# A graph network's sorting stage, unrolled: the table in batches of eight columns, the scatter straight from the records, the projections in pieces

**Profiler page.** One profiled execution on the slowest core, in us unless ns is written; L12 is line 12 of the kernel. 1 busy time (PEld: TensorE's weight loads), 2 busy tenths in 40 slices (PEclk: granted clock), 3 DMA queues, 4 the chain that ended last, 5 costly groups with the idle time before them and its releaser, 6 DMA issues. The chain is left out here.

```text
span 4240.8 us, 46879 instructions
## 1 busy us (share of the span) xinstructions
PE 2606.2 (61%) x9048; PEld 1636.6 (39%) x9049; DVE 1718.6 (41%) x4076; ACT 1047.8 (25%) x2880; POOL 1910.2 (45%) x1900
## 2 busy tenths in 40 slices
PE   0121112866889998999797965554556555555398
PEld 0000001222555555555565643333333333333266
DVE  9500002556555555555132542222223322222479
ACT  0011112766555555555121310000001000000032
POOL 3877773000444444444110004666663566666520
PEclk9965555988999999999898987676666766677599
DMA  3111111113444444444422224333335333333521
GB/s 125 41 27 32 31 29 38 54 65 120 124 137 133 137 139 134 132 141 127 121 93 65 75 72 123 99 95 95 98 97 86 115 96 96 95 99 94 99 71 37
DMA packets 247793, 390.82 MB, mean 92 GB/s; under 512 B 82664, under 2 KB 169323, under 8 KB 246830
## 3 DMA queue, kind: packets, MB, share of 16 engines
q0 software_dynamic: 94976, 250.63, 21.9%
q1 hardware_dynamic: 129802, 110.65, 8.4%
q10 hardware_dynamic: 22948, 28.86, 2.2%
HBM read 308.20 MB, written 67.78 MB: 89 GB/s over the span
## 5 line engine op out<-in xcount | busy, mean ns | idle before, releaser
L1394 POOL DMA_INDIRECT nbr_yg<-y_d,nbr_idx x928 | 877.1, 945 | 458.7 <-issue 247.7
L1471 PE MATMUL nbr_sum<-nbr_yg,nbr_hot 128*128 128x258 f32 x1856 | 675.4, 516 | 636.9 <-issue 284.2
L1471 PEld LDWEIGHTS nbr_sum<-nbr_yg,nbr_hot 128*128 128x128 f32 x1856 | 443.4, 255 | 857.3 <-issue 540.6
L626 POOL DMA_INDIRECT qg<-q_d,rb x464 | 442.3, 953 | 531.3 <-DVE hb L730 429.9
L1433 DVE TENSOR_TENSOR nbr<-nbr_sum,nbr 128x258 f32 x464 | 197.7, 426 | 1017.5 <-remote 601.0
L299 POOL DMA_INDIRECT recs_d<-stage,stage_pos x416 | 452.6, 1088 | 178.2 <-issue 130.3
L492 PE MATMUL acc<-col_hot,lane_hot 128*128 128x464 f16 x832 | 245.1, 415 | 415.5 <-ACT lane_hot L325 266.5
L774 PE MATMUL p_sum<-hb,hot 128*128 128x512 f32 x928 | 456.2, 615 | 53.9 <-DVE deg_src L710 53.9
L325 ACT ACTIVATE lane_hot<-lane_one,val 128x128 f16<-128x128 f16 x832 | 255.8, 388 | 454.4 <-issue 247.8
L675 ACT ACTIVATE hb<-hb 128x512 f32<-128x512 f32 x464 | 288.9, 631 | 315.8 <-DVE hb L730 298.1
L730 DVE TENSOR_TENSOR hb<-p_h,qg 128x512 f32<-128x512 f32 x464 | 304.6, 687 | 98.0 <-PE p_h L765 81.6
(11 more groups left out here) (251 smaller groups left out, 3475.6 us busy)
## 6 DMA issues: line engine op xcount, KB each, us to landing
nbr_yg<-y_d,nbr_idx POOLq DMA_INDIRECT x928
recs_d<-fill SPq DMA_DIRECT2D x16, 493.0 KB, 14.6
rb<-recs_d SPq DMA_DIRECT2D x58, 136.0 KB
qg<-q_d,rb POOLq DMA_INDIRECT x464
stage<-recs SPq DMA_DIRECT2D x52, 136.0 KB
recs_d<-stage,stage_pos POOLq DMA_INDIRECT x416
q_d<-q_out ACTq DMA_DIRECT2D x25, 256.0 KB
p_d<-p_out ACTq DMA_DIRECT2D x25, 256.0 KB
```

The lines of the kernel that those rows point to most:

```text
L626: pool.indirect_dma_start(qg[r][:, :], None, S.q[:, :], bass.IndirectOffsetOnAxis(ap=rb[b][:, r // 2, at:at + 1].bitcast(U32), axis=0)).th ...
L1394: pool.indirect_dma_start(yg[t][:, 0:D], None, S.y[:, :], bass.IndirectOffsetOnAxis(ap=idx[b][:, r:r + 1], axis=0)).then_inc(s_gath[t], 16)
L1471: last_mm = pe.matmul(p_sum[q % SUMS][:, 0:W], hot[t // HB_T][:, t % HB_T, :], yg[t][:, :], start=(j == 0), stop=(j == 1))
```

**Starting point.**

| | before |
|---|---|
| median of 3 runs | 4248.64 us |
| profiled execution, own time | 4242.62 us |
| its span | 4240.8 us |
| TensorE, VectorE, ScalarE, GpSimd busy, share of the span | 61%, 41%, 25%, 45% |
| mean granted TensorE clock | 0.801 |
| last instruction of `stage_prepare` ends | 1032.7 us |

**Task.**

```python
x = x + gnn0(layernorm(x), edge_index, edge_attr)   # messages of 53125 edges, summed at the source node
x = x + ffn0(layernorm(x))                          # experts
x = x + gnn1(layernorm(x), edge_index)              # two layers of neighbour means
x = x + ffn1(layernorm(x))                          # best half of the tokens of each batch

# gnn0: x is (3125, 256), edges (2, 53125), edge features (53125, 16), hidden width 512
msg = concat([x[i_idx], x[j_idx], edge_features], -1)
h = relu(msg @ mW1 + mb1)
agg = segment_sum(h @ mW2 + mb2, i_idx, num_segments=3125)
```

**Modification.** The diff touches `stage_prepare` alone. The sum over the groups moves from a VectorE reduction to 25 matmuls with the identity. The scatter reads the records and their slots where they are, without staging, in 416 unrolled DMAs. GpSimd's subtraction is cut in eight parts, with a small gather behind it. The table is made in 52 batches of eight columns: one broadcast compare, eight column compares and one broadcast product for each, all on VectorE, then 16 matmuls. All loops are unrolled with constant addresses, and the projections are cut in nine pieces a chunk, one behind each batch. SyncE issues the transfers that ScalarE issued. Cut to its core:

```diff
 # sizes
-HB = 8
-UNROLL = HB
-TAB = EC // NT // UNROLL * UNROLL
-BATCH = 8
+TC = 8
+TBUF = 5
+PIECES = 2 * KD + CH
+PLEAD = 3
+APARTS = 8
 # buffers
-        lane, col = m.sb("lane", [P, EC]), m.sb("col", [P, EC])
-        val = m.sb("val", [P, 2, EC])
+        lane = m.sb("lane", [P, EC, 1], F16)
+        val = m.sb("val", [P, EC, 2, 1], F16)
-        lane_one = [m.sb(f"lane_one{b}", [P, P], F16) for b in range(HB)]
-        lane_hot = [m.sb(f"lane_hot{b}", [P, 2, P], F16) for b in range(HB)]
-        col_hot = [m.sb(f"col_hot{b}", [P, NCOL], F16) for b in range(HB)]
+        lane_one = [m.sb(f"lane_one{b}", [P, TC, 1, P], F16) for b in range(2)]
+        lane_hot = [m.sb(f"lane_hot{b}", [P, TC, 2, P], F16) for b in range(TBUF)]
+        col_hot = [m.sb(f"col_hot{b}", [P, TC, NCOL], F16) for b in range(TBUF)]
-        xc = m.sb("xc", [P, CH, D])
+        xc = [m.sb(f"xc{b}", [P, CH, D]) for b in range(2)]
+        place_sum = pq[0][0]
 # SyncE: no staging any more; it now issues the loads of x and the stores of xn, xnT, p and q
-                with sp.Fori(1, EC // (2 * BATCH)) as i:
-                    fill_stages(i)
...
 # GpSimd
-                pool.wait_ge(s_high, 1)
-                pool.tensor_tensor(recs[:, :, 2 + EDGE_DIM:REC], attr[:, :].rearrange("p (c w) -> p c w", w=EDGE_DIM),
-                                   recs[:, :, 2:2 + EDGE_DIM], ALU.subtract).then_inc(s_low, 1)
+                pool.wait_ge(s_members, 1)
+                for n in range(APARTS):
+                    part = slice(n * (EC // APARTS), (n + 1) * (EC // APARTS))
+                    pool.wait_ge(s_high, n + 1)
+                    pool.tensor_tensor(recs[:, part, 2 + EDGE_DIM:REC],
+                                       attr[:, :].rearrange("p (c w) -> p c w", w=EDGE_DIM)[:, part, :],
+                                       recs[:, part, 2:2 + EDGE_DIM], ALU.subtract).then_inc(s_low, 1)
+                pool.indirect_dma_start(first_rows[:, :], None, A.edge_attr[:, :],
+                                        bass.IndirectOffsetOnAxis(ap=C.part_i[:, 0:1].bitcast(U32), axis=0)
+                                        ).then_inc(s_first, 16)
...
-                with pool.Fori(0, EC // (2 * BATCH)) as i:
-                    for b in range(2):
-                        pool.wait_ge(s_stage[b], 32 * i + 32)
-                        pool.nop(nofuse=True)
-                        for j in range(BATCH):
-                            pool.indirect_dma_start(
-                                S.recs[:, :], bass.IndirectOffsetOnAxis(ap=stage_pos[b][:, j:j + 1], axis=0),
-                                stage[b][:, j, :], None).then_inc(s_scat[b], 16)
+                for c in range(EC):
+                    pool.indirect_dma_start(
+                        S.recs[:, :], bass.IndirectOffsetOnAxis(ap=slot_src[:, c:c + 1], axis=0),
+                        recs[:, c, :], None).then_inc(s_scat, 16)
 # ScalarE: the lane_hot products leave it; the copies out of PSUM stay, unrolled
-                def scaled(c, b):
-                    act.wait_ge(s_lane, c + 1)
-                    for k in range(2):
-                        act.activation(lane_hot[b][:, k, :], lane_one[b][:, :], ACT.Copy,
-                                       scale=val[:, k, bass.ds(c, 1)]).then_inc(s_scaled, 1)
...
 # VectorE: order
-                    step.link(dve.memset(ends[:, 0:1], 0.0))
-                    step.link(dve.tensor_copy(ends[:, 1:NT + 1], rank[:, :, EC - 1]))
-                    step.link(dve.tensor_tensor(cnt[:, :], ends[:, 1:NT + 1], ends[:, 0:NT], ALU.subtract))
+                    ends = rank[:, :, EC - 1]
+                    dve.tensor_tensor(cnt[:, 0:1], ends[:, 0:1], zero[:, :], ALU.add).then_inc(s_dve, 1)
+                    dve.tensor_tensor(cnt[:, 1:NT], ends[:, 1:NT], ends[:, 0:NT - 1], ALU.subtract).then_inc(s_dve, 1)
...
-                                                 in1=member[:, b, :], op0=ALU.add, op1=ALU.mult).then_inc(s_dve, 1)
-                    step.link(dve.tensor_reduce(pos[:, :], rank[:, :, :].rearrange("p b c -> p c b"), AX.X, ALU.add))
+                                                 in1=member[:, b, :], op0=ALU.add, op1=ALU.mult).then_inc(s_masked, 1)
+                    dve.wait_ge(s_pos, k + 1)
+                    step.link(dve.tensor_tensor(slot[:, :], place_sum[:, 0:EC], pad_pos[:, :], ALU.add))
 # VectorE: table
-                def hot(c, b):
-                    dve.wait_ge(s_hot_used, c + 1)
-                    dve.tensor_scalar(lane_one[b][:, :], C.iota_b[:, :], lane[:, bass.ds(c, 1)], None,
-                                      ALU.is_equal).then_inc(s_lane, 1)
-                    dve.tensor_scalar(col_hot[b][:, :], C.iota_h[:, :], col[:, bass.ds(c, 1)], None,
-                                      ALU.is_equal).then_inc(s_col, 1)
+                def hot(g):
+                    cols, b = slice(TC * g, TC * g + TC), g % TBUF
+                    if g >= TBUF:
+                        dve.wait_ge(s_hot_used, g - TBUF + 1)
+                    dve.tensor_tensor(lane_one[g % 2][:, :, :, :], iota.to_broadcast([P, TC, 1, P]),
+                                      lane[:, cols, :].rearrange("p c (a b) -> p c a b", a=1).to_broadcast([P, TC, 1, P]),
+                                      ALU.is_equal).then_inc(s_lane, 1)
+                    for j in range(TC):
+                        dve.tensor_scalar(col_hot[b][:, j, :], C.iota_h[:, :], col[:, TC * g + j:TC * g + j + 1], None,
+                                          ALU.is_equal).then_inc(s_dve, 1)
+                    step.n += TC
+                    dve.wait_ge(s_lane, g + 1)
+                    dve.tensor_tensor(lane_hot[b][:, :, :, :], lane_one[g % 2][:, :, :, :].to_broadcast([P, TC, 2, P]),
+                                      val[:, cols, :, :].to_broadcast([P, TC, 2, P]), ALU.mult).then_inc(s_hot, 1)
+
+                for g in range(EC // TC):
+                    if (g + 1) % PIECES == 1 and g // PIECES < NCH:
+                        normalize(g // PIECES)
+                    hot(g)
 # TensorE
+                    for b in range(NT):
+                        pe.wait_ge(s_masked, NT * k + b + 1)
+                        last = pe.matmul(place_sum[:, 0:EC], C.ident[:, :], rank[:, b, :], start=(b == 0), stop=(b == NT - 1))
+                    last.then_inc(s_pos, 1)
+                def place(g):
+                    b = g % TBUF
+                    pe.wait_ge(s_hot, g + 1)
+                    for j in range(TC):
+                        for k in range(2):
+                            last = pe.matmul(acc[k][:, 0:NCOL], lane_hot[b][:, j, k, :], col_hot[b][:, j, :], start=False,
+                                             stop=False)
+                    last.then_inc(s_hot_used, 1)
...
+                for g in range(EC // TC):
+                    place(g)
+                    if 0 <= g - PLEAD < PIECES * NCH:
+                        piece(g - PLEAD)
```

More of the change, by code:

```diff
@@ L192, in stage_prepare @@
         slot_dst = m.sb("slot_dst", [P, EC], I32)
-        lane, col = m.sb("lane", [P, EC]), m.sb("col", [P, EC])
-        val = m.sb("val", [P, 2, EC])
-        ends = m.sb("ends", [P, NT + 1])
+        odd = m.sb("odd", [P, EC])
+        col = m.sb("col", [P, EC])
+        lane = m.sb("lane", [P, EC, 1], F16)
+        val = m.sb("val", [P, EC, 2, 1], F16)
+        zero = m.sb("zero", [P, 1])
         cnt = m.sb("cnt", [P, NT])
+        before_own = m.sb("before_own", [P, NT])
         grp_i = m.sb("grp_i", [P, NT], I32)
@@ L207, in stage_prepare @@
         fill = m.sb("fill", [P, 29, REC])
-        stage = [m.sb(f"stage{b}", [P, BATCH, REC]) for b in range(2)]
-        stage_pos = [m.sb(f"stage_pos{b}", [P, BATCH], U32) for b in range(2)]
-        lane_one = [m.sb(f"lane_one{b}", [P, P], F16) for b in range(HB)]
-        lane_hot = [m.sb(f"lane_hot{b}", [P, 2, P], F16) for b in range(HB)]
-        col_hot = [m.sb(f"col_hot{b}", [P, NCOL], F16) for b in range(HB)]
-        member = m.sb("member", [P, NT, EC], BF16)
-        rank = m.sb("rank", [P, NT, EC])
+        first_rows = m.sb("first_rows", [P, EDGE_DIM])
+        with ExitStack() as sorting:
+            o = Mem(nc, sorting)
+            member = o.sb("member", [P, NT, EC], BF16)
+            rank = o.sb("rank", [P, NT, EC])
+        lane_one = [m.sb(f"lane_one{b}", [P, TC, 1, P], F16) for b in range(2)]
+        lane_hot = [m.sb(f"lane_hot{b}", [P, TC, 2, P], F16) for b in range(TBUF)]
+        col_hot = [m.sb(f"col_hot{b}", [P, TC, NCOL], F16) for b in range(TBUF)]
+        m.sb("spare", [P, (6 * NT * EC - 4 * TC * P - TBUF * TC * 2 * (2 * P + NCOL)) // 4])
         with ExitStack() as early:
             attr = Mem(nc, early).sb("attr", [P, EC * EDGE_DIM])
-        xc = m.sb("xc", [P, CH, D])
+        xc = [m.sb(f"xc{b}", [P, CH, D]) for b in range(2)]
         xnc = m.sb("xnc", [P, CH, D])
@@ L229, in stage_prepare @@
         pq = [[m.ps(f"pq{h}{b}", [P, HID]) for b in range(2)] for h in range(2)]
```

(197 more changed lines are left out.)

47 lines of the change are left out of this document (11 added, 36 removed).

**Forecast.** Scatter and table bound the changed stage: scatter to 643 us, about 110 us lost to VectorE, some 30 us tail, ending near 785 us; with about 3216 us untouched, 4001 us. Expected 4000 us, 8 in 10 between 3890 and 4120 us.

**Effect.** Change in run time: -5.2%.

The kernel after takes 4029.41 us (median of 6 runs, 3998.84 to 4048.46) against 4248.71 us before (6 runs). The ratio is 0.948, 95% interval 0.9457 to 0.9504: 219 us less. The profiled execution, 3998.84 us, is the shortest of the six, with a span of 3996.8 us. The next stage begins at 784.2 us of it, against 1033.2 us before. What follows takes 3212.6 us, against 3207.6 us before. So the whole difference lies in the stage that was changed.

A forecast was written before the change was run, and what follows sets the result against it.

The forecast's parts named there:

- The end is scatter, then table, and the gain is what the table can do under the scatter: Changed stage, ending at 1032.7 us: only 80 of 416 columns done by 706 us, the other 336 after it in 329 us.
- The scatter starts near 65 us: Scatter's first DMA, before at 94.5 us: the 17.5 us reduction and most of the 13.0 us stalled copy go.
- The scan holds one DMA again: Scatter's first DMA: held 20.8 us beside a VectorE scan, and will be again; scatter alone then ends at 643 us.
- Each batch still waits 5.6 us, so the table takes about 630 us and ends beside the scatter: Table: 52 batches need about 338 us of VectorE from near 125 us, with one 5.6 us wait each instead of eight.
- A third of VectorE's table time, 110 us, falls on GpSimd: Scatter beside the table: the two slow each other, so about 110 us of VectorE's table time is added on GpSimd.
- A tail of some 30 us: End of the changed stage: some 30 us allowed behind the scatter and table.
- The stage ends near 785 us: Changed stage: ends near 785 us, 248 us earlier than 1032.7 us, giving 4001 us for the kernel.
- The other side: each batch shuts GpSimd out for all its length: Scatter: 52 x 7.8 = 408 us added to 643 us, stage ends at 1051 us, time 4267 us; chance of slower 0.05.

**Why the prediction came out near, and where it was wrong.**

The kernel became 219 us faster because the destination table is now built underneath the scatter of the records, not behind it. The main cause is the rate of that scatter. With a DMA from GpSimd every 1.3 us or so, the table crawls: 80 of 416 columns in 524 us. With one every 1.9 to 2.4 us it runs at full speed. The change gets that spacing from VectorE's new batches, which hold DMAs up, above all from the two-input products that it moves to VectorE. Three measurements show it. The old kernel with nothing changed but a small clearing behind each DMA, one DMA in 2.07 us, built all 416 columns under the scatter in 402 us. The new kernel with its product moved back to ScalarE, and so a denser scatter, fell back into the crawl and went from 0.948 to 0.967 of the old time. With a product on VectorE that nobody reads added to that, it came to 0.936.

The books of the stage: the table used to end 353 us behind the scatter's last DMA (1032.7 - 679.2), and that is gone. The last DMA comes 96 us later (775.0 against 679.2), and the stage closes 9 us after it. That makes 248 us, and the stage ends 249 us earlier in the profiled execution.

- *The end is scatter, then table, and the gain is what the table can do under the scatter.* Right, and the larger part of the result.
- *The scatter starts near 65 us.* It started at 73.2 us. The copy and the reduction did go, but the sum by 25 matmuls ends 6 us behind VectorE, and eight small VectorE operations beside GpSimd's subtractions take 1.5 to 2.2 us each until 50 us.
- *The scan holds one DMA again.* Right: 21.36 us.
- *Each batch still waits 5.6 us, so the table takes about 630 us and ends beside the scatter.* This is the step that failed. I read the 5.6 us in front of each column's first compare as a wait that starts anew with each stretch of VectorE's work, so that batching would pay it once in eight columns. VectorE never waits in the new kernel; the table is done at 458.8 us, 330 us after its start. The wait hangs on the scatter's rate and not on how VectorE's work is cut up: with the old kernel's scatter slowed to a DMA in 2.07 us, its columns, made one by one as ever, took 0.97 us each. Writing out the old kernel's loops with constant addresses left the crawl as it was (ratio 1.0012). The Trainium skill, in "Runtime: NRT & Kernel Launch", section "Instruction fetch mechanics", says that a taken branch can force a stall for the fetch, and that kernels prefer full unrolling; that run does not bear it out as the cause here.
- *A third of VectorE's table time, 110 us, falls on GpSimd.* Near: in the 330 us of the table GpSimd sent 153 DMAs, where at 1.28 us each 258 fit, so it lost 105 x 1.28 = 134 us. What I had not seen is that this loss is also what lets the table run. The Trainium skill, "SBUF — State Buffer", section "Who interferes with whom", says that a VectorE instruction with two SBUF inputs contends with a GpSimd instruction that reads SBUF; the trace agrees, with 2.83 us against 0.97 us for the DMA that met the product and the compare behind it; in other stretches a DMA was held for 5.03 us, through the one-input column compares as well. The same section reports a probe in which such an operation did not stall GpSimd's DMAs; for this scatter the measurement decides otherwise.
- *A tail of some 30 us.* It was 8.3 us.
- *The stage ends near 785 us.* It ended at 784.2 us in the profiled execution, but that is luck in part, as errors cancel: a start 8 us later, 134 us of loss for 110 us and a second held DMA of 9.8 us on one side, 1.28 us a DMA for 1.34 us (25 us on 416) and a tail 22 us shorter on the other. The median is 30 us above that execution; the phase between the DMAs and the batches (5.03 us a DMA in one stretch, 2.83 us in another) may be why, but that was not shown.
- *The other side: each batch shuts GpSimd out for all its length.* It did so only in stretches, as around 255 us, where one DMA a batch got through. It did not last.

What stays open is what the dense scatter takes from the other engines. Rows of the old kernel in the crawl, two columns and then the end of the stretch:

```profile
354.12 0.25 DVE L457 TENSOR_SCALAR lane_one<-iota_b,lane 128x128 f16<-128x128 f16 x1 [5.08 <-remote]
354.50 0.69 ACT L325 ACTIVATE lane_hot<-lane_one,val 128x128 f16<-128x128 f16 x2 [4.89 <-issue]
355.25 0.95 PE L492 MATMUL acc<-col_hot,lane_hot 128*128 128x464 f16 x2 [4.63 <-DVE col_hot L459]
359.74 0.25 DVE L457 TENSOR_SCALAR lane_one<-iota_b,lane 128x128 f16<-128x128 f16 x1 [4.92 <-issue]
360.12 0.69 ACT L325 ACTIVATE lane_hot<-lane_one,val 128x128 f16<-128x128 f16 x2 [4.92 <-issue]
360.86 0.95 PE L492 MATMUL acc<-col_hot,lane_hot 128*128 128x464 f16 x2 [4.66 <-ACT lane_hot L325]
...
665.75 5.17 PE L527 MATMUL pq<-w_pq,xtc 128*128 128x512 f32 x8
...
706.15 0.60 ACT L352 ACTIVATE p_out<-pq 128x512 f32<-128x512 f32 x1 [40.24 <-remote]
```

A column goes through VectorE, ScalarE and TensorE in 2.1 us, and eight matmuls of a projection in 5.17 us; between columns all three stand still, and `remote` and `issue` name no instruction that they wait for. There are eight buffers, so VectorE may be eight columns ahead of TensorE; yet by 306 us each of the three had done 28 columns, and by 500 us 56. ScalarE's copy at 706.15 us comes 35 us after the matmuls it copies and 26 us after the scatter's last DMA had ended. So by these rows no buffer was missing, and no single engine shows itself as the slow one. Whether the signals between the engines come late or the engines' own instructions do, the trace does not tell.

The Trainium skill, "SBUF — State Buffer", section "Who interferes with whom", says that TensorE and ScalarE never wait on anyone at SBUF's ports; if so, the wait lies elsewhere. The granted clock does not explain it. In the old kernel it was 1.00, the level of 2.4 GHz, from 150 to 220 us, and from 180 us on columns already came 3.5 to 7 us apart; from 240 to 300 us it was 0.50, the level of 1.2 GHz. It was not tried to send fewer or larger records at the same rate of DMAs, nor any spacing between 1.33 and 1.88 us.

**What to carry to other kernels.**

When work that shares no data with a stream of indirect DMAs slows to a crawl beside it, slow the stream before rewriting the work: here a pause that took a DMA from 1.3 to 2.07 us gave the other engines their full speed back, in an otherwise unchanged kernel. The best spacing should be the densest that leaves them free, and only while they have work; in the new kernel three engines stand idle for 325 us while the scatter finishes. Before one engine is blamed for such a crawl, count how far the engines stand apart: here all three were on the same column of a ring of eight buffers, so none of them was short of a buffer.

**What the runs showed of the hardware that I had not expected.**

- Beside indirect DMAs at 1.28 to 1.34 us each, instructions of other engines came 1.4 us apart with no wait between them: TensorE's loads and matmuls in the new kernel with its product on ScalarE, VectorE's two compares of a column in the old kernel from 180 to 195 us. Beside DMAs at 1.88 us and more on average the table ran at full speed.
- The crawl does not set in at once. With the product on ScalarE, TensorE ran freely beside DMAs at 1.28 us from 180 to 194 us and then slowed; in the kernel after, a layer norm of 8 us lets six DMAs through at 1.28 us and TensorE's weight loads beside them stay 0.43 us apart.
- Useless work on VectorE made a kernel faster: 119 us of products that nobody reads took the ratio from 0.967 to 0.936, below the 0.948 of the new kernel itself.
- The order of a batch against GpSimd's DMAs can lock into a phase: eight DMAs in a row, 5.03 us each, one a batch, and in another stretch three a batch.
